# Groups 1 and 2 of a two-layer graph network worked by two tiles at a time, with layer 0's last products moved into group 0's waits

## The diff under test

Layer 0's products come in the order 0, 2, 3, 4, 5, 6, 7, 1, into other PSUM banks for groups 1 and 7, and all of groups 5 to 7 and 1 stand before the end of group 1's neighbour sums. Group 1's products stay in PSUM, where four fp32 matmuls with the copied sums (`srow`) add the neighbour term; VectorE then does the relu and residual from PSUM. Groups 1 and 2 go through the residual, the norm, the turn, the split and layer 1's products by two tiles at a time, with other work of TensorE between the halves. Where ScalarE copies the high parts, and where the row of group 1 is closed, changes as well. Groups 3 to 7 keep their order.

```diff
-AHEAD = {1: 6, 2: 6, 3: 6}
-SPLIT_BEHIND = {0: (9, 12, 14), 1: (10, 13, 15), 2: (11, 14, 15), 3: (12, 15, 15), 4: (13, 15, 15), 5: (15, 15, 15),
-                6: (15, 15, 15)}
+PAIRED = (1, 2)
+L0_ORDER = [0, 2, 3, 4, 5, 6, 7, 1]
+SPLIT_BEHIND = {0: (6, 9, 6, 12), 1: (4, 8, 8, 12), 2: (7, 10, 11, 14), 3: (12, 15, 12, 15), 4: (13, 15, 13, 15),
+                5: (15, 15, 15, 15), 6: (15, 15, 15, 15)}
...
-        L0_BANK = {g: work if g == 6 else [L4, L5] for g in range(GROUPS)}
+        L0_BANK = {0: [L4, L5], 1: acc0, 6: work, 7: [acc0[1], work[0]]}
+        L0_BANK.update({g: [L4, L5] for g in range(2, 6)})
-        TP_BANK = [T, L5]
+        TP_BANK = {g: [T, L5 if g else acc0[0]] for g in range(GROUPS)}
...
-                        split, first, last = SPLIT_BEHIND[g - 1]
-                        if c == split:
-                            x1_high(g - 1)
+                        pair0, first, pair1, last = SPLIT_BEHIND[g - 1]
+                        if c == pair0:
+                            x1_high(g - 1, 0)
+                        if c == pair1 and g - 1 not in PAIRED:
+                            x1_high(g - 1, 1)
                         if c == first:
                             y_high(g - 1, (0, 1))
+                        if c == pair1 and g - 1 in PAIRED:
+                            x1_high(g - 1, 1)
                         if c == last:
                             y_high(g - 1, (2, 3))
...
+            def residual(g, tiles):
                 x = x_in[g]
+                if g == 1:
+                    dve.wait_ge(S["summed"], tiles[-1] + 1)
+                    dve.wait_ge(x_got[g], 16)
+                    for k in tiles:
+                        nc.vector.scalar_tensor_tensor(out=x[:, k * D:(k + 1) * D], in0=of_tile(acc0, k), scalar=0.0,
+                                                       in1=x[:, k * D:(k + 1) * D], op0=ALU.max, op1=ALU.add
+                                                       ).then_inc(S["u_ready"], 1)
+                    return
...
+            FIRST, LAST, ALL = range(0, 2), range(2, TPG), range(TPG)
             for g in range(GROUPS):
+                copy_sums(g)
+                if g == 2:
+                    close_row(1)
+                if g == 1:
+                    residual(g, FIRST)
+                    columns_sum(g)
+                else:
+                    columns_sum(g)
+                    degrees(g)
+                if g in PAIRED:
+                    if g != 1:
+                        residual(g, FIRST)
+                    normed(g, FIRST)
+                    residual(g, LAST)
+                    split_x1(g, 0)
+                    normed(g, LAST)
+                    take_l1(g, FIRST)
+                    split_x1(g, 1)
+                    take_l1(g, LAST)
+                    neighbour_scale(g)
...
+            def neighbour_term(tiles):
+                pe.wait_ge(S["wnparts_ready"], 1)
+                for k in tiles:
+                    pe.wait_ge(S["srow_ready"], TPG + k + 1)
+                    mm(of_tile(acc0, k), srow[:, k * P:(k + 1) * P], wnparts[:, :], start=False, stop=True,
+                       skip_group_check=True).then_inc(S["summed"], 1)
...
+            columns(0)
+            for n in range(8, 12):
+                layer0_products(n)
+            neighbour_sums(1, 0, 6 * CT)
+            turn_x1(0, 0)
+            turn_x1(0, 1)
+            layer0_products(12)
+            for k in range(TPG):
+                layer1_products(0, k)
+            layer0_products(13)
+            layer0_products(14)
+            neighbour_sums(1, 6 * CT, 13 * CT)
+            layer0_products(15)
+            neighbour_sums(1, 13 * CT, JT)
+            neighbour_term((0, 1))
+            columns(1)
+            neighbour_term((2, 3))
+            pe.wait_ge(S["l0_taken"], 14)
+            row_until(1, 0, TPG)
+            turn_x1(1, 0)
+            pe.wait_ge(S["u_ready"], 2 * TPG)
+            row_0(0, (0, 1))
+            layer1_products(1, 0)
+            layer1_products(1, 1)
+            turn_x1(1, 1)
+            row_0(0, (2, 3))
+            neighbour_sums(2, 0, 9 * CT)
+            layer1_products(1, 2)
+            layer1_products(1, 3)
+            diagonal(1)
+            neighbour_sums(2, 9 * CT, JT)
+            row_0(1, (0,))
+            columns(2)
+            row_0(1, (1, 2))
+            pe.wait_ge(S["own_ready"], TPG)
+            row_until(2, 0, 6)
+            turn_x1(2, 0)
+            row_until(2, 6, 2 * TPG)
+            layer1_products(2, 0)
+            layer1_products(2, 1)
+            row_0(1, (3,))
+            turn_x1(2, 1)
+            neighbour_sums(3, 0, 7 * CT)
+            layer1_products(2, 2)
+            layer1_products(2, 3)
+            diagonal(2)
```

More of the change, by code:

```diff
@@ L88, in build @@
         x_in = [quarter(5, 3)] + [quarter(6, e) for e in range(4)] + [quarter(0, 1), quarter(4, 1), quarter(5, 1)]
-        x1 = [spare[:, :], quarter(7, 2), quarter(0, 0), x0T[:, :], quarter(3, 1)] + x_in[EARLY:]
+        x1 = [spare[:, :], quarter(7, 2), x0T[:, :], quarter(0, 0), quarter(3, 1)] + x_in[EARLY:]
         own = [quarter(7, 3)] + [selfs[:, :]] * (GROUPS - 1)
@@ L102, in build @@
         wnsum = sb("wnsum", [P, D], F32)
+        wnparts = sb("wnparts", [P, D], F32)
+        comb = sb("comb", [P, 2], F32)
         biasb = sb("biasb", [P, D], F32)
@@ L149, in build @@
         names = """w0_in xc_in wn_in ident_in raw_in bcomb_in ones_set zeros_set prep xs_ready
-            turned xT_taken l0_ready l0_taken wprod_ready wprod_taken wmax_ready wsum_ready wscale_steps
+            comb_in wnparts_ready turned xT_taken l0_ready l0_taken wprod_ready wprod_taken wmax_ready wsum_ready wscale_steps
             wscale_ready wparts_ready bcs_ready bias_steps biasb_ready mask_ready s_ready srow_ready comb_ready
-            comb_taken ssum_ready scol_ready dmax_ready rdeg_ready nb_scale_ready pre_ready u_ready st_ready mv_ready
+            comb_taken ssum_ready scol_ready dmax_ready rdeg_ready nb_scale_ready pre_ready summed u_ready st_ready mv_ready
             inv_steps rstd_ready x1_ready tp_ready x1hi_ready x1lo_ready l1_ready yhi_ready ylo_ready l1_taken
@@ L200, in _ @@
             pool.dma_start(wn_r, wnT).then_inc(S["wn_in"], 16)
+            pool.dma_start(comb[:, :], comb_d).then_inc(S["comb_in"], 16)
             for g in (2, 3):
@@ L233, in convert, with x1_high @@
                                      ).then_inc(S["mask_ready"], 1)
[L235 to L238, removed]
+            def x1_high(g, p):
+                act.wait_ge(S["tp_ready"], 2 * g + p + 1)
+                nc.scalar.copy(x1T_hi[p][:, :], TP_BANK[g][p][:, :]).then_inc(S["x1hi_ready"], 1)
             def y_high(g, tiles):
@@ L264, in _ @@
                     if g >= 1:
-                        split, first, last = SPLIT_BEHIND[g - 1]
-                        if c == split:
-                            x1_high(g - 1)
+                        pair0, first, pair1, last = SPLIT_BEHIND[g - 1]
[3 more added lines that the diff above has]
+                            x1_high(g - 1, 1)
                         if c == first:
                             y_high(g - 1, (0, 1))
+                        if c == pair1 and g - 1 in PAIRED:
+                            x1_high(g - 1, 1)
                         if c == last:
                             y_high(g - 1, (2, 3))
-            x1_high(GROUPS - 1)
+            x1_high(GROUPS - 1, 0)
+            x1_high(GROUPS - 1, 1)
             y_high(GROUPS - 1, range(TPG))
@@ L310, in take_l0, with copy_sums @@
             def take_l0(g, half):
-                dve.wait_ge(S["l0_ready"], 2 * g + half + 1)
+                dve.wait_ge(S["l0_ready"], 2 * L0_ORDER.index(g) + half + 1)
                 nc.vector.tensor_copy(l0_32[:, g * GD + half * 2 * D:g * GD + (half + 1) * 2 * D],
                                       L0_BANK[g][half][:, :]).then_inc(S["l0_taken"], 1)
-            def degrees(g):
+            def copy_sums(g):
                 dve.wait_ge(S["s_ready"], g + 1)
@@ L319, in degrees, with columns_sum @@
                                           ).then_inc(S["srow_ready"], 1)
+            def columns_sum(g):
                 dve.wait_ge(S["comb_ready"], g + 1)
@@ L324, in degrees @@
                                         ).then_inc(S["comb_taken"], 1)
+            def degrees(g):
+                n = g + 1 if g == 0 else g
                 dve.wait_ge(S["comb_taken"], g + 1)
@@ L327, in degrees @@
                 nc.vector.tensor_reduce(ssum[:, :], parts[:, :, 0:3], AX.X, ALU.add).then_inc(S["ssum_ready"], 1)
-                dve.wait_ge(S["ssum_ready"], g + 1)
+                dve.wait_ge(S["ssum_ready"], n)
                 nc.vector.scalar_tensor_tensor(out=scol[:, :], in0=parts[:, :, 3], scalar=0.0, in1=ssum[:, :],
@@ L369, in inv_std @@
                                                op0=ALU.add, op1=ALU.mult).then_inc(done, 1)
-            def chain(g):
-                degrees(g)
```

(136 more changed lines are left out.)

## What the kernel has to compute

```python
x = layernorm(x + gnn0(x, adj))
x = layernorm(x + gnn1(x, adj))

def gnn0(x, adj):                       # layer 0
    s = adj @ x[:, 0]
    s = where(sum(adj, axis=1) > 0, s, 0)
    neigh_term = s[:, None] * sum(w_neigh, axis=1)[None, :]
    return relu(x @ w_self.T + neigh_term)

def gnn1(x, adj):                       # layer 1
    mask = (adj > 0)
    deg = sum(mask, axis=1, keepdims=True)
    agg = mask @ x / maximum(deg, 1)
    combined = concat([x @ W_self + b_self, agg @ W_nb + b_nb], axis=-1)
    return relu(combined @ W_comb + b_comb)
```

## The kernel as it stood

| | |
|---|---|
| median of 3 runs | 361.14 us (360.4 to 361.44) |
| the profiled execution, its own time | 360.97 us |
| its span | 359.2 us |
| TensorE matmul busy | 340.4 us (95%) |
| VectorE busy | 202.6 us (56%) |
| ScalarE busy | 166.3 us (46%) |
| chain that ended last, by engine | PE 72%, DMA 19%, DVE 4%, ACT 3% |
| bytes moved | 80.88 MB, some 410 GB/s up to 120 us |

### Its profile

The page is one execution under the profiler, slowest core; times in us unless marked ns, Lnnn a source line. Parts: engine busy times, 40 slices in busy tenths (PEclk is TensorE's granted clock), DMA queues, the critical chain, the costliest instruction groups (busy, mean ns, idle before and its releaser), DMA issues.

```text
span 359.2 us, 6862 instructions
## 1 busy us (share of the span) xinstructions
PE 340.4 (95%) x2775; PEld 268.6 (75%) x2775; DVE 202.6 (56%) x759; ACT 166.3 (46%) x205; POOL 13.8 (4%) x26
## 2 busy tenths in 40 slices
PE   7988969989999999999999999999999999999992
PEld 4765645756857867876896788678877888888882
DVE  3435694775946746625905650466015999461965
ACT  1435878979697766575673663200011224220200
POOL 8000000000000000000000210000000000000000
PEclk9999998999999999999999999999999999999999
DMA  7999999999999959996994893000000112200110
GB/s 274 410 387 410 410 407 410 404 408 411 407 409 384 388 177 330 343 322 229 328 347 162 292 348 125 1 2 2 0 2 2 59 60 88 89 32 29 47 44 29
DMA packets 23855, 80.88 MB, mean 225 GB/s; under 512 B 2720, under 2 KB 3376, under 8 KB 23824
## 3 DMA queue, kind: packets, MB, share of 16 engines
q1 hardware_dynamic: 21456, 72.16, 52.9%
q0 software_dynamic: 2368, 8.28, 6.1%
HBM read 76.24 MB, written 4.19 MB: 224 GB/s over the span
## 4 chain that ended last, share of the span: by engine, by line
PE 72%; DMA 19%; DVE 4%; ACT 3%; issue 0%; SPq 0%; DVEq 0%
PE work L685 36%; DMA arena<-adjT_dram 19%; PE acc L685 10%; PE L L733 8%; PE L L685 6%; PE T L733 3%; PE S L669 2%; PE T L685 2%; PE S L685 2%; ACT mask L232 2%; PE T L678 1%; PE work L623 1%; PE L L718 1%; PE T L718 1%; DVE yhl L379 0%
## 5 line engine op out<-in xcount | busy, mean ns | idle before, releaser
L685 PE MATMUL work<-yhl,mask 128*128 128x256 f16 x1312 | 147.0, 273 | 0.0
L685 PEld LDWEIGHTS work<-yhl,mask 128*128 128x128 fp8e4 x1312 | 128.4, 98 | 16.4
L232 ACT ACTIVATE mask<-arena 128x1024 fp8e4<-128x1024 int32 x95 | 98.7, 1055 | 47.3 <-DMA arena<-adjT_dram 47.1
L685 PE MATMUL acc<-yhl,mask 128*128 128x256 f16 x384 | 44.4, 273 | 0.0
L685 PEld LDWEIGHTS acc<-yhl,mask 128*128 128x128 fp8e4 x384 | 37.1, 98 | 6.6 <-issue 2.5
L232 ACT ACTIVATE mask<-mask 128x1024 fp8e4<-128x1024 int32 x33 | 34.2, 1055 | 11.1 <-DMA mask<-adjT_dram 11.1
L413 DVE TENSOR_TENSOR x1T_lo<-T,x1T_hi 128x512 f16<-128x512 f32 x8 | 5.5, 692 | 56.3 <-ACT x1T_hi L238 56.3
L278 ACT ACTIVATE mask<-mask,shift,rstd 128x256 f32<-128x256 f32 x20 | 10.4, 589 | 38.8 <-DVE shift L573 38.8
L420 DVE SCALAR_TENSOR_TENSOR yhl<-L,yhl 128x256 f16<-128x256 f32 x24 | 10.2, 424 | 23.8 <-ACT yhl L244 23.7
L669 PE MATMUL S<-mask,xs 128*32 128x512 fp8e4 x256 | 19.2, 382 | 4.4 <-ACT mask L232 4.4
L238 ACT CAST x1T_hi<-T 128x512 f16<-128x512 f32 x8 | 4.6, 577 | 39.4 <-PE T L718 39.4
(11 more groups left out here) (138 smaller groups left out, 353.6 us busy)
## 6 DMA issues: line engine op xcount, KB each, us to landing
arena<-adjT_dram SPq DMA_DIRECT2D x95, 512.0 KB, 7.1
mask<-adjT_dram SPq DMA_DIRECT2D x33, 512.0 KB, 8.2
mask<-xtile_dram POOLq DMA_DIRECT2D x7, 512.0 KB, 7.1
mask<-xT_dram POOLq DMA_DIRECT2D x6, 512.0 KB, 19.2
out_dram<-mask SPq DMA_DIRECT2D x10, 256.0 KB, 2.1
mask<-xtile_dram SPq DMA_DIRECT2D x1, 512.0 KB, 4.0
mask<-wc_dram POOLq DMA_DIRECT2D x1, 512.0 KB, 14.5
out_dram<-spare SPq DMA_DIRECT2D x2, 256.0 KB, 2.4
```

Source lines behind the costliest of these rows:

```text
L232: nc.scalar.activation(mask8[:, o:o + CT * IW], stage[slot_of(n)], ACT.Sign, saturate=False).then_inc(S["mask_ready"], 1)
L685: last = mm(dst, mask8[:, o:o + P], yhl[:, (2 * j + part) * D:(2 * j + part + 1) * D], start=(clear and part == 0), stop=(stop and part == ...
```

## Timing with the edit

The kernel needs nearly the same time, 0.35% more.

The kernel takes 362.79 us (median of 20 runs, 362.22 to 364.04), where the kernel before took 361.21 us beside it (20 runs): a ratio of 1.0035, 95% interval 1.0021 to 1.0049. It is slower by 0.35%, some 1.3 us by the ratio and 1.58 us by the two medians; faster was forecast.

A forecast was written before the change was run, and what follows sets the result against it. TensorE was taken to bound the kernel, never waiting from about 104 to 340 us. Savings of 6.3 us less 1.0 and 2.8 us gave 2.5 us: 358.6 us, 8 times in 10 between 356.6 and 360.4 us.

The forecast's parts named there:

- neighbour term: Group 1: four added fp32 products on TensorE, put at 1.0 us from 1.99 us for eight.
- waits and slow products: Groups 0 to 2: 2.56 us of layer 0 copies, 1.70 us, 1.29 us and 0.78 us could go, 6.3 us.
- new and moved waits: Groups 1 and 2, VectorE's half chains, and ScalarE's DMA-paced conversions up to about 101 us: 2.8 us of waits, an estimate.
- TensorE's own work is otherwise the same, in another order: Apart from the four added products, TensorE's work was taken as only reordered, with no cost entered.
- reaches the end unchanged: From about 104 to 340 us TensorE never waits, so what it gains earlier arrives at the end undiminished.
- the slow products: Behind group 0's turns: eight fp32 products in 3.28 us against 1.99 us later, clock 0.83; 1.29 us perhaps spared.
- The way to the other side: Half chains and DMA-paced conversions become waits over 5 us in groups 1 and 2, lower clock after; 361.8 us; slower 0.05.

## Review

### Why the prediction was wrong

The prediction said 358.6 us, 2.5 us less: 6.3 us of waits and slow products would go from groups 0 to 2, four products for the neighbour term would add 1.0 us, new and moved waits 2.8 us. Measured were 362.79 us against 361.21 us.

**The step that failed: "TensorE's own work is otherwise the same, in another order".** The sum put the new order at nothing, and the order was the cost: when the transposes of group 0's neighbour sums begin, the changed kernel is 2.10 us late and has 3.72 us of products more to make, 5.82 us in all. The change takes group 1's two pairs of layer 0 products out of the start of the kernel, a hunk that the sum passed over:

```diff
             turn_x(2)
             turn_x(3)
-            layer0_products(2)
-            layer0_products(3)
             neighbour_sums(0, 4, 10)
```

At 14.7 us TensorE has little else to do: it waits for mask chunks that come as fast as the DMA brings them. Products there were free. The timeline of TensorE before the change:

```profile
14.70 3.72 PE L623 MATMUL L<-w,x0T 128*128 128x256 f32 x16 [0.35 <-DVE x0T L306]
18.35 0.40 PE L669 MATMUL S<-mask,xs 128*32 128x512 fp8e4 x4
20.48 0.39 PE L669 MATMUL S<-mask,xs 128*32 128x512 fp8e4 x2 [1.72 <-ACT mask L232]
20.80 7.17 PE L623 MATMUL L<-w,mask 128*128 128x256 f32 x32
```

and after it:

```profile
15.51 0.39 PE L747 MATMUL S<-mask,xs 128*32 128x512 fp8e4 x2 [1.15 <-ACT mask L239]
17.91 0.39 PE L747 MATMUL S<-mask,xs 128*32 128x512 fp8e4 x2 [2.01 <-ACT mask L239]
20.52 0.61 PE L747 MATMUL S<-mask,xs 128*32 128x512 fp8e4 x2 [2.22 <-ACT mask L239]
21.07 9.86 PE L692 MATMUL L<-w,mask 128*128 128x256 f32 x32
```

The chunk's sums at about 20.5 us start at the same time in both. But the 3.72 us of products ahead of them are gone, to be made later, and the same 32 instructions that follow take 9.86 us instead of 7.17 us. Two windows say why (busy us of TensorE, its weight loads, VectorE, ScalarE and GpSimd, then granted clock, DMA share, GB/s), first of the kernel before, then of the kernel after:

```profile
14.00:20.00 6.00, 4.41 (x24) 3.18 (x22) 2.63 (x4) 2.75 (x3) 0.00 (x0) 1.00 1.06 396
20.00:26.00 6.00, 5.52 (x26) 4.70 (x27) 1.39 (x2) 2.49 (x3) 0.00 (x0) 1.00 0.99 382
...
14.00:20.00 6.00, 1.14 (x8) 0.31 (x6) 1.25 (x2) 2.70 (x3) 0.00 (x0) 0.98 1.05 405
20.00:26.00 6.00, 5.48 (x14) 4.05 (x15) 0.69 (x1) 2.06 (x3) 0.00 (x0) 0.50 1.00 359
```

After the change TensorE was busy for 1.14 us of the first six, and the next six ran at a granted clock of 0.50, the lower of its two levels, 1.2 GHz of 2.4. Before the change it was busy for 4.41 us of the first six and the clock stayed at 1.00. The Trainium skill (TensorE: Matmul & The Clock Gate, section "HAM oscillation — how this bites in real kernels") describes a kernel whose TensorE waits for DMA between short bursts and so runs the next burst at half clock; the trace agrees, with the 0.50 above behind waits of 1.15 to 2.22 us.

**The main cause, and what shows it.** The emptied early place makes the kernel slower; it costs the 5.82 us above. That move alone, made in the kernel before, took it from 361.1 to 366.62 us (four runs, 364.35 to 367.95; ratio 1.0124, 1.0053 to 1.0194); its one trace doesn't divide the loss cleanly, since the clock had fallen there ahead of the place too. And the clock's part of it is as large as the measured loss: with matmuls of zeros in the early waits, and nothing else different, the changed kernel took 361.32 us where it took 363.06 us unchanged on the same chip, and can't be told from the kernel before (1.0005, 0.9982 to 1.0027). With the clock up, the rest of the change breaks even: the pushed products and the neighbour term cost 3.72 + 1.96 = 5.68 us, about what groups 0 to 2 win, 6.35 us, as the ledger shows. Main is meant by size, 5.82 us against the term's 1.96 us: with the four matmuls of the term left out and the early clock still low (0.77 from 20 to 30 us) the changed kernel took 361.58 us, so the smaller cost too was enough to tip the balance.

**The ledger**, by the start of the transposes of each group's neighbour sums (us, from one trace of each kernel):

| transposes of the sums of | before | after | later by |
|---|---|---|---|
| group 0 | 42.69 | 44.79 | 2.10 |
| group 2 | 90.09 | 92.07 | 1.98 |
| group 3 | 113.98 | 115.41 | 1.43 |
| span | 359.2 | 360.6 | 1.4 |

At group 0 the changed kernel is 2.10 us late and still has 3.72 us of products more to make: 5.82 us behind. At group 2 all of layer 0 is done in both, and it is 1.98 us behind: 3.84 us are won back, with the neighbour term's 1.96 us in the chain paid on top, so 5.80 us gross. Group 2 gives 0.55 us. What is left at group 3 reaches the end unchanged, as the prediction said it would.

**Too small: what groups 0 to 2 win.** The prediction had 6.3 us of waits and slow products going and 2.8 us of new or moved waits coming: 3.5 us net. The ledger gives 5.80 + 0.55 = 6.35 us, and that is net, since the waits that stayed or came are in the trace; that it is close to the 6.3 us is chance. TensorE from the transposes of group 0's sums to those of group 3's (columns as above), before and after:

```profile
42.69:113.98 71.29, 65.77 (x484) 45.10 (x485) 48.71 (x171) 59.94 (x72) 1.59 (x3) 0.98 1.02 406
...
44.79:115.41 70.62, 68.91 (x509) 48.80 (x509) 50.05 (x189) 55.90 (x69) 1.59 (x3) 1.00 1.00 385
```

It is idle for 5.52 us of this stretch before and for 1.71 us after: 3.81 us are won there. The new waits were put at 2.8 us; what is left is 0.30, 0.48, 0.48 and 0.43 us, 1.69 us in all. The other 2.54 us are faster work: the changed kernel has 5.68 us more to do in the stretch and is busy for only 3.14 us longer, at a mean granted clock of 1.00 instead of 0.98. The prediction had 1.29 us for the slow products. All this was won with the pushed products at hand to fill the waits, and can't be counted on for a kernel that keeps them at the start.

**Wrong in size: the neighbour term.** It was put at 1.0 us, from eight instructions in 1.99 us read as eight products. In the timeline an fp32 product is two instructions, and these are the term's rows of the kernel after:

```profile
69.27 1.10 PE L702 MATMUL acc<-wnparts,srow 128*128 128x256 f32 x4 [0.48 <-DVE srow L329]
...
70.65 1.03 PE L702 MATMUL acc<-wnparts,srow 128*128 128x256 f32 x4
```

Twice the forecast on the engine: 1.96 us in the chain of waits, where these rows overlap a little. With the term left out the changed kernel took 361.58 us against 363.06 us, but its trace shows only 0.9 us less in that stretch, so what the term costs in the end stays open.

**The way to the other side** was named as half chains (VectorE's norm for two tiles at a time) and ScalarE's conversions, paced by the DMA, turning into waits of over 5 us in groups 1 and 2. Its time, 361.8 us, came near by luck; its mechanism didn't happen: those groups win time.

**Open:** whether the rest of the change is worth having. With group 1's products back at the start and its neighbour term on VectorE, and the work by two tiles and the filled waits kept, the kernel took 360.93 us, a ratio of 0.9982 to the kernel before with an interval from 0.9950 to 1.0014. In its trace it is 0.97 us behind the kernel before at group 0 (43.66 against 42.69 us) and 1.15 us ahead at group 3 (112.83 against 113.98 us). Where more could have been won, the trace shows waits for masks of 0.45 and 0.55 us near 64 us and one of 2.30 us for VectorE's norm of group 1's first two tiles; that these are the whole reason is not shown.

### What to carry to other kernels

When work is moved into a later wait, look first at what it leaves: a place where the engine waits for DMA makes work free, and moving it out gives the wait back. Then price the work that follows the new hole at the lower clock too, from rows of the same kernel behind a stretch with long waits: here the eight instructions behind group 0's turns, 3.28 us instead of 1.89 us, were such rows. If the place must be left, matmuls of zeros in the waits are a cheap way to test, and to remove, the clock's part.

### What the runs showed of the hardware

The clock fell behind waits of 1.15, 2.01 and 2.22 us with short sums between them; the products after them ran at half the clock (0.50 from 20 to 26 us) and took 9.86 us instead of 7.17 us. With 18 matmuls of zeros in these waits, 1.47 us for six, the windows from 10 to 30 us had a clock of 1.00. TensorE's work on zeros thus held the clock as group 1's real products did.
